# All dequantization scales loaded by broadcast, half of chunk 6's result after the last projection, and the last half chunk in two units

### What does this kernel compute?

```python
# x (8, 256, 1024) f32; adapter ids (8,); A (8, 1024, 16); B (8, 16, 1024)
# weight_packed (1024, 512) uint8, centroids (16,), scales (1024, 16)
Bx = jnp.einsum('bni,bri->bnr', x, B[ids])
out = jnp.einsum('bnr,bor->bno', Bx, A[ids])          # LoRA, rank 16
idx = stack([weight_packed >> 4, weight_packed & 15]) # two 4-bit codes per byte
W = centroids[idx].reshape(O, -1) * jnp.repeat(scales, 64, axis=1)
return x + jnp.einsum('bsk,ok->bso', out, W)
```

### Which lines change?

The scales of all 16 steps are loaded with a broadcast over both halves of the partitions, in five pieces that stand between the loads of words and x; the splitting, the spreading matmuls, their PSUM copies and three warming matmuls are gone. Step 0's LOW comparison moves to ScalarE. The fourth centroid load, the ids and the adapter constants are issued by GpSimd instead of ScalarE, and ScalarE runs a small Relu early. ScalarE's copies of B x and of M stand later in its program, and x chunks enter B x in another order. Chunk 6's result is made in two halves, one of them after the last projection, and the last half chunk is added and stored in two units of 512 tokens.

```diff
+UNITS = [(i // 2, i % 2 * HALF, HALF) for i in range(2 * CH - 1)] + [(CH - 1, HALF, TG), (CH - 1, HALF + TG, TG)]
...
-LOW_ON_ACT = [s for s in range(1, STEPS)]
+LOW_ON_ACT = [s for s in range(STEPS)]
...
-BX_AT = {1: (0,), 2: (1,), 3: (2,), 4: (3, 4), 5: (5, 6), 6: (7,)}
+BX_AT = {1: (0, 1), 2: (2,), 3: (3,), 4: (4,), 5: (5,), 6: (6, 7)}
...
-SPREAD = 2 * ST
+SCALE_PIECES = [(0, 2), (2, 4), (4, 8), (8, 12), (12, STEPS)]
...
-        def load_late_scales(queue, qt):
-            for q in range(2):
-                queue.dma_start(scale_late[q * P // 2:(q + 1) * P // 2, qt * ST - SPREAD:(qt + 1) * ST - SPREAD, :],
-                                scales[q, qt * ST:(qt + 1) * ST, :].partition_broadcast(P // 2)).then_inc(
-                                    s_late[qt - SPREAD // ST], 16)
+        def load_scales(queue, piece):
+
+            u0, u1 = SCALE_PIECES[piece]
+            width = SUB * OQ
+            queue.dma_start(scale_sb[:, u0:u1, :].rearrange("p s n -> p (s n)"),
+                            bass.AP(scales.tensor, u0 * width, [[STEPS * width, 2], [0, P // 2], [1, (u1 - u0) * width]])
+                            ).then_inc(s_sc[piece], 16)
...
             sp.dma_start(bn_sb[:, :], Bn).then_inc(s_b, 16)
-            load_scales(sp, (0, 1, 2))
+            load_scales(sp, 0)
             load_words(sp, 1)
-            for c in range(4):
+            load_scales(sp, 1)
+            for c in range(3):
+                load_x(c)
+            load_scales(sp, 2)
+            for c in range(3, 5):
                 load_x(c)
             load_words(sp, 2)
-            for c in range(4, CH):
+            for c in range(5, CH):
                 load_x(c)
-            load_late_scales(sp, 2)
-            load_late_scales(sp, 3)
+            load_scales(sp, 3)
+            load_scales(sp, 4)
             y_out = outT.rearrange("(c q) t -> q c t", q=P)
-            for i in range(2 * CH):
-                c, n = i // 2, i % 2 * HALF
+            for i, (c, n, size) in enumerate(UNITS):
                 sp.wait_ge(s_res, i + 1)
-                sp.dma_start(y_out[:, c, n:n + HALF], x_sb[:, c, n:n + HALF]).then_inc(s_out, 16)
+                sp.dma_start(y_out[:, c, n:n + size], x_sb[:, c, n:n + size]).then_inc(s_out, 16)
...
-            load_centroids(act, (2, 3))
-            act.dma_start(ids_sb[:, :], ids.partition_broadcast(P)).then_inc(s_ids, 16)
-            act.dma_start(con[:, C_ADAPTER:NCONST], consts[:, C_ADAPTER:NCONST]).then_inc(s_sides, 16)
...
+            load_centroids(act, (2,), s_cent)
+            act.wait_ge(s_zeros, 1)
+            nc.scalar.activation(early[:, :], zeros[:, 0:1], ACT.Relu)
...
             for step in range(STEPS):
-                if step:
-                    copy_scales(step - 1)
                 if on_act(step, HIGH):
                     compare(step, HIGH)
+                if step == max(BX_AT) + SLOTS_OF_MATCHES:
+                    act.wait_ge(s_own, 1)
+                    act.wait_ge(s_bx, 1)
+                    for b in range(BPG):
+                        nc.scalar.activation(bxs[:, b * SEQ:(b + 1) * SEQ], ps[:, BX_BANK, b * SEQ:(b + 1) * SEQ],
+                                             ACT.Copy, scale=own[:, b:b + 1]).then_inc(s_bxs, 1)
+                if step % ST == SLOTS_OF_MATCHES and step > ST:
+                    copy_m(step // ST - 1)
                 if on_act(step, LOW):
                     compare(step, LOW)
...
-                if step == max(BX_AT) + 1:
...
-                if step % ST == 1 and step > ST:
-                    copy_m(step // ST - 1)
...
             nc.gpsimd.memset(zeros[:, :], 0.0).then_inc(s_zeros, 1)
+            load_centroids(pool, (3,), s_cent_last)
+            pool.dma_start(ids_sb[:, :], ids.partition_broadcast(P)).then_inc(s_ids, 16)
+            pool.dma_start(con[:, C_ADAPTER:NCONST], consts[:, C_ADAPTER:NCONST]).then_inc(s_sides, 16)
...
-            def add_x(c, h):
-                dve.wait_ge(s_y, 2 * c + h + 1)
-                dst = x_sb[:, c, h * HALF:(h + 1) * HALF]
-                bank = y_banks(c) + 2 * h
-                nc.vector.tensor_tensor(dst, ps[:, bank:bank + 2, :].rearrange("p b n -> p (b n)"), dst,
-                                        ALU.add).then_inc(s_res, 1)
+            def add_x(c):
+                for _, first, size in (unit for unit in UNITS if unit[0] == c):
+                    dve.wait_ge(s_y, 2 * c + first // HALF + 1)
+                    dst = x_sb[:, c, first:first + size]
+                    bank = y_banks(c) + first // TG
+                    nc.vector.tensor_tensor(dst, ps[:, bank:bank + size // TG, :].rearrange("p b n -> p (b n)"), dst,
+                                            ALU.add).then_inc(s_res, 1)
...
-            warm_up(KEEP_WARM)
             pe.wait_ge(s_table, 1)
             for step in range(STEPS):
                 look_up(step)
-                if step == 0:
-                    spread_scales(0)
-                else:
+                if step:
                     project(step - 1)
-                if step + 1 < SPREAD:
-                    spread_scales(step + 1)
                 for c in BX_AT.get(step, ()):
                     add_bx(c)
                 for c in Y_AT.get(step, ()):
-                    result(c)
+                    result(c, range(NG) if step < STEPS - 1 else range(NG // 2))
             project(STEPS - 1)
+            result(CH - 2, range(NG // 2, NG))
             result(CH - 1)
```

More of the change, by code:

```diff
@@ L55 @@
 OH = OQ // 2
-SPREAD = 2 * ST
+SCALE_PIECES = [(0, 2), (2, 4), (4, 8), (8, 12), (12, STEPS)]
 Y_AT = {8: (0,), 9: (1,), 10: (2,), 11: (3,), 13: (4,), 14: (5,), 15: (6,)}
 WARM_UP = 16
-KEEP_WARM = 3
 XP = 3
 STACKED = QTS - 1
-SR = 2 * STEPS
 SLOTS = P // RANK
@@ L121, in build @@
         w_sb = sb("w_sb", [P, 2, SUB * OQ], F32)
[L122 to L128, removed]
+        scale_sb = sb("scale_sb", [P, STEPS, SUB * OQ], F32)
         an_sb = sb("an_sb", [P, D], F32)
@@ L157, in build @@
         table = sb("table", [P, CPG, PARTS, KK], F16)
+        early = sb("early", [P, 1], F32)
         zeros = sb("zeros", [P, P], BF16)
@@ L167, in build @@
         s_con, s_ids, s_cent, s_b, s_a = sem("consts_in"), sem("ids_in"), sem("cent_in"), sem("b_in"), sem("a_in")
+        s_cent_last = sem("last_group_cent_in")
         s_pk = [sem(f"packed_in{n}") for n in range(3)]
[L169 to L173, removed]
+        s_sc = [sem(f"scales_in{n}") for n in range(len(SCALE_PIECES))]
         s_x = [sem(f"x_in{c}") for c in range(CH)]
@@ L209, in load_words, with load_centroids @@
                             .broadcast_to([KK, GROUPS, u1 - u0, WORDS])).then_inc(s_pk[piece], 16)
-        def load_centroids(queue, groups):
+        def load_centroids(queue, groups, done):
             place = lambda c: c // CPG * KK * CPG + c % CPG
@@ L216, in load_centroids @@
                 queue.dma_start(cent_sb[g:P:GROUPS, :].rearrange("p (h l) -> p h l", l=2),
[L217 to L222, removed]
-        def load_late_scales(queue, qt):
-            for q in range(2):
-                queue.dma_start(scale_late[q * P // 2:(q + 1) * P // 2, qt * ST - SPREAD:(qt + 1) * ST - SPREAD, :],
-                                scales[q, qt * ST:(qt + 1) * ST, :].partition_broadcast(P // 2)).then_inc(
-                                    s_late[qt - SPREAD // ST], 16)
+                                bass.AP(cent.tensor, low, [[CPG, KK], [high - low, 2], [1, 2]])).then_inc(done, 16)
+        def load_scales(queue, piece):
[4 more added lines that the diff above has]
+                            ).then_inc(s_sc[piece], 16)
         @block.sync
@@ L233, in load_x @@
                 sp.dma_start(x_sb[:, c, :], xT[c * P:(c + 1) * P, :]).then_inc(s_x[c], 16)
-            load_centroids(sp, (0, 1))
+            load_centroids(sp, (0, 1), s_cent)
             sp.dma_start(an_sb[:, :], A).then_inc(s_a, 16)
@@ L238, in _ @@
             sp.dma_start(bn_sb[:, :], Bn).then_inc(s_b, 16)
-            load_scales(sp, (0, 1, 2))
+            load_scales(sp, 0)
             load_words(sp, 1)
-            for c in range(4):
+            load_scales(sp, 1)
[3 more added lines that the diff above has]
+            for c in range(3, 5):
                 load_x(c)
             load_words(sp, 2)
-            for c in range(4, CH):
+            for c in range(5, CH):
                 load_x(c)
-            load_late_scales(sp, 2)
-            load_late_scales(sp, 3)
+            load_scales(sp, 3)
+            load_scales(sp, 4)
             y_out = outT.rearrange("(c q) t -> q c t", q=P)
-            for i in range(2 * CH):
-                c, n = i // 2, i % 2 * HALF
+            for i, (c, n, size) in enumerate(UNITS):
                 sp.wait_ge(s_res, i + 1)
-                sp.dma_start(y_out[:, c, n:n + HALF], x_sb[:, c, n:n + HALF]).then_inc(s_out, 16)
-            sp.wait_ge(s_out, 16 * 2 * CH)
```

(27 more changed lines are left out.)

### What did one profiled run look like?

One profiled execution on the slowest core, in us unless ns is written; L12 is line 12 of the kernel. 1 busy time (PEld: TensorE's weight loads), 2 busy tenths in 40 slices (PEclk: granted clock), 3 DMA queues, 4 the chain that ended last, 5 costly groups with the idle time before them and its releaser, 6 DMA issues.

```text
span 91.4 us, 1905 instructions
## 1 busy us (share of the span) xinstructions
PE 78.2 (86%) x779; PEld 37.0 (41%) x779; DVE 76.2 (83%) x131; ACT 58.8 (64%) x48; POOL 4.6 (5%) x11
## 2 busy tenths in 40 slices
PE   5990699795999999999999499999999799998400
PEld 2330697123354444444444244342544355464100
DVE  0064999999999999999969699999999989595850
ACT  0000858279992995637079999999999999901000
POOL 1000139200000000000000000000000000000000
PEclk9999579999999999999999999999999999999975
DMA  0659999999999999999500002808392561947695
GB/s 7 86 224 345 246 428 419 419 423 416 423 423 409 427 427 258 197 229 226 122 4 0 0 11 113 346 0 335 124 396 70 210 249 72 380 183 290 276 402 240
DMA packets 5400, 22.52 MB, mean 246 GB/s; under 512 B 1072, under 2 KB 1328, under 8 KB 3984
## 3 DMA queue, kind: packets, MB, share of 16 engines
q1 hardware_dynamic: 4800, 22.22, 66.9%
q10 hardware_dynamic: 592, 0.18, 0.9%
HBM read 14.01 MB, written 8.39 MB: 245 GB/s over the span
## 4 chain that ended last, share of the span: by engine, by line
PE 57%; DVE 17%; ACT 11%; DMA 6%; issue 3%; ACTq 2%; DVEq 1%
PE ps L514 20%; PE ps L538 12%; PE ps L574 10%; ACT match L266 9%; PE ps L559 8%; DMA ids_sb<-ids 6%; DVE match L400 5%; PE ps L532 5%; DVE x_sb L429 4%; PE ps L551 2%; DVE code L379 2%; ACTq L216 1%; ACT scale_sb L276 1%; DVEq L110 1%; ACTq L284 1%
## 5 line engine op out<-in xcount | busy, mean ns | idle before, releaser
L514 PE MATMUL ps<-match,table 128*32 128x512 bf16 x512 | 31.5, 380 | 3.0 <-ACT match L266 2.3
L266 ACT ACTIVATE match<-code,value,nvalue 128x2048 bf16<-128x2048 uint16 x15 | 31.4, 2094 | 1.7 <-DVE code L379 1.7
L400 DVE TENSOR_SCALAR match<-code,value 128x2048 bf16<-128x2048 uint16 x41 | 30.7, 803 | 0.4
L514 PEld LDWEIGHTS ps<-match,table 128*32 128x32 f16 x512 | 12.6, 96 | 24.4 <-issue 6.4
L429 DVE TENSOR_TENSOR x_sb<-ps,x_sb 128x1024 f32<-128x1024 f32 x16 | 18.8, 1218 | 2.9 <-PE ps L574 2.8
L266 ACT ACTIVATE match<-code,ntop,value 128x2048 bf16<-128x2048 uint16 x8 | 16.8, 2096 | 0.0
L538 PE MATMUL ps<-w_sb,asel 128*128 128x256 f32 x48 | 13.6, 405 | 0.0
L574 PE MATMUL ps<-bxs,m_sb 32*128 32x512 f32 x64 | 10.3, 640 | 0.4 <-ACT m_sb L282 0.4
L538 PEld LDWEIGHTS ps<-w_sb,asel 128*128 128x128 f32 x48 | 8.1, 189 | 5.7 <-issue 4.7
L379 DVE TENSOR_SCALAR code<-words 128x1024 uint16<-128x1024 uint16 x24 | 8.6, 421 | 0.1
L559 PE MATMUL ps<-x_sb,bsel 128*32 128x512 f32 x64 | 8.1, 601 | 0.0
(11 more groups left out here) (51 smaller groups left out, 36.1 us busy)
## 6 DMA issues: line engine op xcount, KB each, us to landing
x_sb<-xT SPq DMA_DIRECT2D x8, 1024.0 KB, 18.1
outT<-x_sb SPq DMA_DIRECT2D x16, 512.0 KB, 2.8
scale_late<-scales SPq DMA_DIRECT2D x4, 512.0 KB, 29.4
words<-packed SPq DMA_DIRECT2D x1, 1024.0 KB, 18.1
words<-packed SPq DMA_DIRECT2D x1, 768.0 KB, 7.8
an_sb<-A SPq DMA_DIRECT2D x1, 512.0 KB, 3.9
bn_sb<-B SPq DMA_DIRECT2D x1, 512.0 KB, 7.2
words<-packed SPq DMA_DIRECT2D x1, 256.0 KB, 5.7
```

The costliest lines, as they stand in the source:

```text
L266: nc.scalar.activation(match[:, slot, j].rearrange("p n q o -> p (n q o)"), code[:, par, half_of].rearrange("p n q u o -> p (n q u o)"), A ...
L400: nc.vector.tensor_scalar(match[:, step % SLOTS_OF_MATCHES, j].rearrange("p n q o -> p (n q o)"), code[:, par, half_of].rearrange("p n q u ...
L514: last = nc.tensor.matmul(ps[t * KK:(t + 1) * KK, W_BANK[slot], :], table[:, j, k, :], columns, start=(j == ORDER[0] and k == 0), stop=(j ...
```

### How long did it take before?

| what | value |
|---|---|
| time, median of 3 runs | 93.16 us (93.06 to 93.33) |
| profiled execution, its own time | 93.21 us |
| span of the profile | 91.4 us |
| TensorE busy | 78.2 us (86%) |
| VectorE busy | 76.2 us (83%) |
| ScalarE busy | 58.8 us (64%) |
| DMA | 22.52 MB, mean 246 GB/s |

### Faster or slower?

Change in run time: +64.2%.

The kernel takes 152.65 us (152.35 to 154.59, four runs) against 93.22 us of the kernel before, measured beside it: a ratio of 1.642 (95% interval 1.630 to 1.654). That is 59.4 us slower.

What follows compares the result with a forecast made beforehand. From the second step VectorE has almost no idle time and TensorE little, while loads fill the DMA engines until 45.7 us. Sum: 93.16 + 0.6 - 0.9 + 0.5 = 93.4 us, range 91.6 to 94.8.

Steps and rivals of the forecast that it cites:

- 2 MB ahead of the last x chunk: +0.6 us: Last x chunk lands at about 45.7 us instead of 36.5, so TensorE's last LoRA matmuls begin then, not at 45.08: +0.6 us.
- ScalarE's stop goes: -0.9 us: ScalarE no longer stops between 43 and 46 us before step 8's comparisons; VectorE gains only its 0.88 us idle time: -0.9 us.
- The tail: +0.5 us: At the end, VectorE finishes about 0.9 us later, waiting for chunk 6's second half; a 256 KB last store returns 0.4: +0.5 us.
- The start: eaten by the loads: Step 1's lookup loses its 1.06 us wait for ScalarE, VectorE has one comparison less; the loads were expected to eat this.

### Why was the prediction wrong?

**The main cause, missed.** The forecast was 93.4 us (91.6 to 94.8); the kernel takes 152.65 us. The cause is the form of the new scale loads: one transfer over both halves of the partitions, whose source pattern has the two halves outermost (`[[STEPS * width, 2], [0, 64], [1, n]]`). It runs on 2 of the 16 DMA engines: in the changed kernel's trace the DMA share is 0.13 and the rate 54 GB/s. With each load made as two transfers of 64 partitions, whose source has 64 outermost, the same bytes in the same order took 102.42 us: 50.2 of the 59.4 us lie in this one number. With that 64 written as 4 times 16, and nothing else changed, the rate plateau was 107 to 112 GB/s and the time 124.44 us (one run). The traces count the engines too: as the data of one transfer of scales land, its semaphore is raised twice with 2 outermost, four times with 4, and 16 times with 64. In the kernel before, with only the loads of the scales of steps 8 to 15 put into the slow form, 93.00 us became 97.67 us (one run).

The Trainium skill, page "DMA: Bandwidth & Descriptors", says the same under "Rules for kernel authors": the engine count follows the slowest dimension of the access patterns whose size isn't 1, so a small outermost dimension confines the whole transfer to at most that many engines. The traces agree: 54 GB/s at a DMA share of 0.13 for 2, 107 to 112 GB/s for 4, and a share of about 1 for 64.

**The step that failed.** I took the duration of the new loads from the scales of steps 8 to 15 in the kernel before (2 MB in 9.2 us) and treated them as the same kind of load. The bytes and the partitions per step are the same; the access pattern isn't. In the slow form 2 MB alone took about 39 us, from 36.7 to 75.6 us, when only this form was put into the kernel before. Before, `partition_broadcast` on one half puts 64 outermost. The diff showed the 2, and I did not read it as a property of the transfer.

**Why it cost so much.** An x chunk is spread over all 16 engines, and its share on the two engines that carry the scales stands behind them. Of the 16 semaphore increments of the fourth x chunk, 14 had come by 43.5 us and the last two at 72.5 and 75.4 us; TensorE waited 26.1 us for it, and 40.9 us for x in all. From 61 to 75 us no compute engine worked. The queue backs up too: five of the eight x issues last 4.5 to 15.6 us instead of about 0.5 us, so the last x chunk is issued only at 48.9 to 61.6 us. Behind x the wait goes on: the scales of steps 8 to 11 land at 108.5 us, where VectorE has waited 12.2 us for them and TensorE 9.7 us behind it. With only the scales of steps 8 to 15 in this form and none ahead of x, in the kernel before, the form cost 4.7 us.

**"2 MB ahead of the last x chunk: +0.6 us."** The direction was right, the size wrong. The prediction let only the last chunk come later. With each load made as two transfers of 64 partitions the last chunk's matmuls began at 50.64 us, not at 45.7 us, and several earlier chunks were late as well, which the sum had left out. Without 1.5 MB of these early loads (steps 2 to 7 then used the scales of steps 0 and 1) the time fell from 102.42 to 95.96 us. So even in the good form this term is about 6.5 us, not 0.6.

**"ScalarE's stop goes: -0.9 us."** The stop for B x before step 8's comparisons went, but I did not look at where ScalarE's copies of M went. In that run without the early loads the projection of step 8 waits 4.85 us for the copy that now follows a comparison of step 11. The gain never showed in a time: even with the early loads gone, the kernel stays 2.5 us above the one before, of which the tail is 1.1 us. That the late copy makes the other 1.4 us is argued from the trace, not shown; the order of the x chunks and the loads moved to GpSimd were not tested by themselves.

**The tail: +0.5 us.** The prediction added 0.9 us for VectorE's wait on the second half of chunk 6 and took 0.4 us off for a smaller last store. The first mechanism was right: half a result takes 1.13 us where the whole takes 1.14 us, and VectorE waits for the second half. The second went the other way: with the tail alone put into the kernel before, the 256 KB stores landed 3.5 us after their issue, the 512 KB stores 2.8 us in the median. That kernel took 94.54 us against 93.46 us, +1.1 us.

**The start: eaten by the loads.** This held, and more strongly than forecast. In the changed kernel itself the first scales land only at 20.9 us. With each load made as two transfers, step 0 was scaled at 15.65 us instead of the 19.73 us of the kernel before; the gain of 4 us was lost to the waits for x chunks that began at 19 us.

### What carries over to other kernels?

Before taking a load's rate from another load, compare the outermost sizes of both access patterns: a DMA share of 0.13 beside a rate of 54 GB/s is the mark of a transfer on 2 engines. A slow transfer costs much in front of others in its queue, since a later load that uses all engines is complete only when its share on the few loaded engines has landed: here the x loads landed 12 to 32 us after the other 14 engines had delivered their share. At the end of the queue the same form cost 4.7 us. A broadcast load that replaces work of idle engines is paid for in the queue: ask which load stands behind it and when it is needed.

### What did the runs show of the hardware that was not expected?

- A transfer whose source pattern has 2 outermost runs at 54 GB/s, one with 4 at 107 to 112 GB/s, one with 64 outermost, one row to 64 partitions, at 191 to 211 GB/s (0.88 to 1.06 DMA share), the x loads over 128 partitions at about 420 GB/s. Why the broadcast to 64 partitions reaches only half of the last at a full DMA share isn't shown; nothing was run on it.
- A load over all engines waits for the two that other loads fill: in the changed kernel each x load had 14 of its 16 semaphore increments 12 to 32 us before the last one. With the slow transfers pending, one issue on the queue lasted up to 15.57 us for x and 19.5 us for the last scales.
- The long waits also lowered TensorE's clock: the granted clock was 0.50 between 61 and 75 us, when the engine stood still (the lower of its two levels, 1.2 GHz), and 32 lookup matmuls that began at 77.12 us, right after it, took 3.52 us instead of 1.91 us. The mean clock of the span was 0.763, against 0.962 before.
